# Low parts of six weight halves made by ScalarE and accumulating DMA instead of VectorE, with the engine orders rearranged

## The diff under test

The first six splits (QKV, output and adapter weights) stay as they are. For the two halves each of the gate, up and down weights, ScalarE still writes the high part and then also writes the negated high part into the low buffer; GpSimd then issues an accumulating DMA that adds the plain weight from memory to it, two transfers for each gate or up half and one for each down half. The readers wait for these transfers. The orders of TensorE, ScalarE and VectorE in the head and in all steps are set anew; of these only the head is shown, cut. One of two loads of the exp and ln table in ScalarE's head is dropped.

```diff
+        w_negated = sem("w_negated")
+        w_lo_in = [sem(f"w_lo_in{n}") for n in range(6)]
...
+        BY_DMA = [
+            (raw_gate[:, :, :, 0:P], gate_hi[:, :, :, 0:P], gate_lo[:, :, :, 0:P], gate_in, 16, gate_v[:, :, :, 0:P]),
+            (raw_up[:, :, :, 0:P], up_hi[:, :, :, 0:P], up_lo[:, :, :, 0:P], up_in, 16, up_v[:, :, :, 0:P]),
...
+            (raw_wd[1], wd_hi[:, 1], wd_lo[:, 1], wd_in, 32, wd_v[1]),
+        ]
+        GATE_0, UP_0, GATE_1, UP_1, DOWN_0, DOWN_1 = range(len(BY_DMA))
...
+            for n in range(len(BY_DMA)):
+                pool.wait_ge(w_negated, n + 1)
+                for k in range(KH if n < DOWN_0 else 1):
+                    lo, w = (part[:, k] if n < DOWN_0 else part for part in (BY_DMA[n][2], BY_DMA[n][5]))
+                    nc.gpsimd.dma_start(lo, w, accum_op=ALU.add).then_inc(w_lo_in[n], 16)
+
             add_to_x1(0)
...
                 if is_first(i) and j == 0:
-                    pe.wait_ge(w_ready, GATE_UP_SPLIT[m])
+                    pe.wait_ge(w_lo_in[GATE_1 if m else GATE_0], 16 * KH)
+                    pe.wait_ge(w_lo_in[UP_1 if m else UP_0], 16 * KH)
...
                 if is_first(i) and m == 0:
-                    pe.wait_ge(w_ready, ALL_SPLIT)
+                    pe.wait_ge(w_lo_in[DOWN_0], 16)
+                    pe.wait_ge(w_lo_in[DOWN_1], 16)
...
 TensorE's head:
                 project(1, "k0")
+                cond(2)
                 project(1, "q0")
-                cond(2)
                 project(1, "k1")
                 project(1, "q1")
                 project(1, "v0")
+                project(1, "v1")
                 out_proj(0)
-                project(1, "v1")
                 project(2, "k0")
+                project(2, "q0")
                 lora_in(0)
-                project(2, "q0")
+                project(2, "k1")
                 adapted(0)
-                project(2, "k1")
...
+            def high_and_negated(n):
+                raw, hi, lo, arrived, count, _ = BY_DMA[n]
+                act.wait_ge(arrived, count)
+                nc.scalar.copy(hi, raw)
+                nc.scalar.activation(lo, raw, ACT.Copy, scale=-1.0).then_inc(w_negated, 1)
...
 ScalarE's head:
                 attn_hi(0, 0)
-                split_weight(6)
+                split_weight(4)
                 attn_hi(0, 1)
-                phi_terms(1, 1)
+                split_weight(5)
+                high_and_negated(0)
                 phi_terms(1, 2)
+                phi_terms(1, 3)
                 x1_hi_part(0, 0)
                 x1_hi_part(0, 1)
...
+                phi_terms(2, 0)
+                high_and_negated(1)
+                high_and_negated(2)
                 xa_hi_part(0)
...
 VectorE's head:
                 k_scan(0, 0)
+                split_weight(2)
                 phi_sum(0, 1)
                 phi_sum(0, 2)
                 ratio_terms(0, 0)
                 k_scan(0, 1)
-                split_weight(2)
                 cond_lo(1)
...
-                split_weight(8)
...
-                split_weight(9)
...
-                split_weight(10)
...
-                split_weight(11)
```

More of the change, by code:

```diff
@@ L294, in adaln_attn_ffn @@
             (raw_lb, lb_hi[:], lb_lo[:], wproj_in, 48),
[L295 to L300, removed]
-        ]
-        QKV_SPLIT, OUT_SPLIT, PROJ_SPLIT, GATE_UP_SPLIT, ALL_SPLIT = 2, 3, 6, (8, 10), len(SPLITS)
+        ]
+        QKV_SPLIT, OUT_SPLIT, PROJ_SPLIT = 2, 3, 6
+        gate_v, up_v = (w.rearrange("(h p) j q -> p h j q", p=P) for w in (w_gate, w_up))
+        wd_v = w_down.rearrange("(m p) (j n) -> m p j n", p=P, j=MEMB)
+        BY_DMA = [
+            (raw_gate[:, :, :, 0:P], gate_hi[:, :, :, 0:P], gate_lo[:, :, :, 0:P], gate_in, 16, gate_v[:, :, :, 0:P]),
+            (raw_up[:, :, :, 0:P], up_hi[:, :, :, 0:P], up_lo[:, :, :, 0:P], up_in, 16, up_v[:, :, :, 0:P]),
+            (raw_gate[:, :, :, P:], gate_hi[:, :, :, P:], gate_lo[:, :, :, P:], gate_in, 16, gate_v[:, :, :, P:]),
+            (raw_up[:, :, :, P:], up_hi[:, :, :, P:], up_lo[:, :, :, P:], up_in, 16, up_v[:, :, :, P:]),
+            (raw_wd[0], wd_hi[:, 0], wd_lo[:, 0], wd_in, 32, wd_v[0]),
+            (raw_wd[1], wd_hi[:, 1], wd_lo[:, 1], wd_in, 32, wd_v[1]),
+        ]
+        GATE_0, UP_0, GATE_1, UP_1, DOWN_0, DOWN_1 = range(len(BY_DMA))
         def made(t, name):
@@ L966, in step_2 @@
                 guess_inverse(3)
-                cond_hi(4)
+                magnitude(1, 6)
                 silu_set()
                 silu_gate(2, 0)
+                cond_hi(4)
                 magnitude(1, 7)
+                magnitude(2, 0)
                 exp_ln_set()
@@ L980, in step_2 @@
                 silu_set()
+                silu_gate(2, 1)
+                sparse_hi_part(1, 1, 0)
+                sparse_hi_part(1, 1, 1)
+                silu_gate(2, 2)
+                attn_hi(3, 0)
+                attn_hi(3, 1)
                 silu_gate(2, 3)
-                sparse_hi_part(1, 1, 0)
-                magnitude(2, 0)
+                silu_gate(2, 4)
                 magnitude(2, 1)
@@ L1016, in step_3 @@
                 phi_terms(5, 0)
+                magnitude(3, 0)
                 phi_terms(5, 1)
+                silu_set()
+                silu_gate(3, 2)
+                exp_ln_set()
                 phi_terms(5, 2)
                 phi_terms(5, 3)
+                silu_set()
+                silu_gate(3, 3)
                 sparse_hi_part(2, 1, 0)
-                silu_set()
-                silu_gate(3, 2)
                 sparse_hi_part(2, 1, 1)
-                silu_gate(3, 3)
+                magnitude(3, 1)
+                magnitude(3, 2)
                 attn_hi(4, 0)
-                magnitude(3, 1)
                 attn_hi(4, 1)
-                magnitude(3, 2)
                 magnitude(3, 3)
                 silu_gate(3, 4)
+                x1_hi_part(4, 0)
+                x1_hi_part(4, 1)
+                sparse_hi_part(3, 0, 0)
                 silu_gate(3, 5)
                 silu_gate(3, 6)
-                x1_hi_part(4, 0)
-                x1_hi_part(4, 1)
+                down_out(2)
+                sparse_hi_part(3, 0, 1)
                 xa_hi_part(4)
                 magnitude(3, 4)
-                sparse_hi_part(3, 0, 0)
-                sparse_hi_part(3, 0, 1)
+                silu_gate(3, 7)
+                h2_hi_part(4, 0)
                 magnitude(3, 5)
-                silu_gate(3, 7)
-                down_out(2)
-                h2_hi_part(4, 0)
+                h2_hi_part(4, 1)
                 magnitude(3, 6)
-                h2_hi_part(4, 1)
                 magnitude(3, 7)
@@ L1056, in step @@
                 phi_terms(u, 1)
+                phi_terms(u, 2)
+                magnitude(i, 0)
+                phi_terms(u, 3)
                 silu_set()
                 silu_gate(i, 1)
-                exp_ln_set()
-                phi_terms(u, 2)
-                magnitude(i, 0)
                 sparse_hi_part(i - 1, 1, 0)
-                phi_terms(u, 3)
-                sparse_hi_part(i - 1, 1, 1)
-                silu_set()
                 silu_gate(i, 2)
                 silu_gate(i, 3)
+                magnitude(i, 1)
+                magnitude(i, 2)
+                sparse_hi_part(i - 1, 1, 1)
                 attn_hi(t, 0)
@@ L1096, in late_step @@
                 silu_gate(i, 1)
+                magnitude(i, 0)
                 attn_hi(t, 0)
                 attn_hi(t, 1)
+                magnitude(i, 1)
                 silu_gate(i, 2)
                 silu_gate(i, 3)
-                magnitude(i, 0)
+                magnitude(i, 2)
                 sparse_hi_part(i - 1, 1, 0)
-                magnitude(i, 1)
-                magnitude(i, 2)
                 sparse_hi_part(i - 1, 1, 1)
+                silu_gate(i, 4)
+                x1_hi_part(t, 0)
+                x1_hi_part(t, 1)
+                silu_gate(i, 5)
                 magnitude(i, 3)
-                silu_gate(i, 4)
-                silu_gate(i, 5)
-                x1_hi_part(t, 0)
                 magnitude(i, 4)
-                x1_hi_part(t, 1)
+                xa_hi_part(t)
                 down_out(i - 1)
                 magnitude(i, 5)
-                xa_hi_part(t)
+                sparse_hi_part(i, 0, 0)
                 silu_gate(i, 6)
-                sparse_hi_part(i, 0, 0)
                 sparse_hi_part(i, 0, 1)
+                h2_hi_part(t, 0)
+                silu_gate(i, 7)
+                h2_hi_part(t, 1)
                 magnitude(i, 6)
-                silu_gate(i, 7)
                 magnitude(i, 7)
-                h2_hi_part(t, 0)
-                h2_hi_part(t, 1)
             def last_step():
                 silu_gate(TILES - 1, 0)
+                magnitude(TILES - 1, 0)
                 sparse_hi_part(TILES - 2, 1, 0)
@@ L1190, in head @@
                 silu_gate(0, 1)
+                magnitude(0, 0)
+                silu_gate(0, 2)
+                silu_gate(0, 3)
```

(208 more changed lines are left out.)

119 lines of the change are left out of this document (49 added, 70 removed).

## The program it belongs to

```python
w = weights[conditions]; c = einsum('bct,bcd->bdt', x, w)
q, k, v = split(c @ W_qkv.T); q = elu(q) + 1; k = elu(k) + 1
out = q * cumsum(k * v) / (q * cumsum(k) + 1e-9)
x = x + (out @ W_out.T) * 16 ** -0.5
h = x @ W.T + ((x @ A[idx].T) @ B[idx].T) * s[idx]
h = silu(h @ w_gate) * (h @ w_up)
g = h in groups of 4; keep the 2 largest |g| of each group, zero the others
x = x + h_sparse @ w_down
```

## Baseline

| what | value |
| --- | --- |
| time, median of 3 | 428.81 us (428.41 to 429.39) |
| the profiled execution's own time, its span | 429.13 us, 427.3 us |
| TensorE, busy in the span | 418.1 us (98%) |
| VectorE, busy in the span | 390.0 us (91%) |
| ScalarE, busy in the span | 247.1 us (58%) |
| TensorE, VectorE, ScalarE from 20 to 40 us | 18.15, 19.50, 14.36 us |
| TensorE, VectorE, ScalarE from 40 to 60 us | 19.76, 19.64, 13.72 us |
| TensorE, VectorE, ScalarE from 60 to 80 us | 19.45, 19.93, 11.58 us |
| TensorE, VectorE, ScalarE from 80 to 420 us | 339.96, 321.38, 199.97 us |
| granted clock of TensorE, 10 to 16 us, 16 to 18 us, 18 us to 424 us | 0.50, 0.79, 1.00 |

### One profiled run, no edit

One profiled execution on the slowest core, in us unless ns is written; L12 is line 12 of the kernel. 1 busy time (PEld: TensorE's weight loads), 2 busy tenths in 40 slices (PEclk: granted clock), 3 DMA queues, 4 the chain that ended last, 5 costly groups with the idle time before them and its releaser, 6 DMA issues.

```text
span 427.3 us, 5315 instructions
## 1 busy us (share of the span) xinstructions
PE 418.1 (98%) x1930; PEld 344.5 (81%) x1930; DVE 390.0 (91%) x483; ACT 247.1 (58%) x369; POOL 15.7 (4%) x21
## 2 busy tenths in 40 slices
PE   7989999999999999999999999999999999999997
PEld 4777878888888888888888888888888888888885
DVE  2599999999999899999999998998999999978895
ACT  3577574556746694557634888267861846524440
POOL 6000000000010000100000100010000100100010
PEclk9799999999999999999999999999999999999999
DMA  5794000040003400204000340203004210210013
GB/s 144 209 364 158 32 0 2 0 151 3 0 2 49 154 2 0 38 13 155 2 0 1 55 149 2 72 26 51 0 2 147 29 23 0 23 28 0 2 14 85
DMA packets 18330, 23.35 MB, mean 55 GB/s; under 512 B 5616, under 2 KB 11296, under 8 KB 18304
## 3 DMA queue, kind: packets, MB, share of 16 engines
q1 hardware_dynamic: 15456, 17.98, 12.5%
q0 software_dynamic: 2144, 4.18, 6.4%
q10 hardware_dynamic: 704, 0.85, 0.7%
HBM read 14.68 MB, written 8.32 MB: 54 GB/s over the span
## 4 chain that ended last, share of the span: by engine, by line
PE 85%; DVE 0%; issue 0%; DVEq 0%
PE low_ps L453 15%; PE low_ps L454 15%; PE low_ps L455 15%; PE high_ps L453 13%; PE high_ps L454 13%; PE high_ps L455 13%; PE low_ps L473 2%; PE low_ps L637 1%; PE high_ps L637 1%; DVE y L1431 0%; DVEq L1430 0%; DVE phi L1259 0%
## 5 line engine op out<-in xcount | busy, mean ns | idle before, releaser
L893 ACT ACTIVATE silu<-low_ps 128x512 f32<-128x512 f32 x64 | 37.7, 595 | 29.4 <-PE low_ps L455 29.2
L453 PE MATMUL high_ps<-h_lo,up_hi 128*128 128x512 f32 x128 | 49.9, 390 | 0.6 <-DVE hid L1358 0.6
L453 PE MATMUL low_ps<-h_lo,gate_hi 128*128 128x512 f32 x128 | 50.4, 393 | 0.0
L454 PE MATMUL low_ps<-h_hi,gate_lo 128*128 128x512 f32 x128 | 49.8, 389 | 0.0
L455 PE MATMUL low_ps<-h_hi,gate_hi 128*128 128x512 f32 x128 | 49.8, 389 | 0.0
L454 PE MATMUL high_ps<-h_hi,up_lo 128*128 128x512 f32 x128 | 49.8, 389 | 0.0
L455 PE MATMUL high_ps<-h_hi,up_hi 128*128 128x512 f32 x128 | 49.8, 389 | 0.0
L1358 DVE TENSOR_TENSOR hid<-silu,high_ps 128x512 f32<-128x512 f32 x64 | 42.7, 678 | 3.3 <-PE high_ps L455 2.7
L453 PE MATMUL high_ps<-sparse,wd_hi 128*128 128x512 f32 x112 | 43.6, 389 | 0.0
L455 PE MATMUL high_ps<-sparse,wd_hi 128*128 128x512 f32 x112 | 43.6, 389 | 0.0
L454 PE MATMUL high_ps<-sparse,wd_lo 128*128 128x512 f32 x112 | 43.6, 389 | 0.0
(11 more groups left out here) (159 smaller groups left out, 890.7 us busy)
## 6 DMA issues: line engine op xcount, KB each, us to landing
xcol<-in_x_cols SPq DMA_DIRECT2D x8, 512.0 KB, 4.1
out_y<-x SPq DMA_DIRECT2D x7, 512.0 KB, 3.1
out_y<-y POOLq DMA_DIRECT2D x7, 512.0 KB, 6.0
xrow<-in_x_rows SPq DMA_DIRECT2D x6, 512.0 KB
hid<-in_w_gate SPq DMA_DIRECT2D x1, 1024.0 KB, 6.5
hid<-in_w_up SPq DMA_DIRECT2D x1, 1024.0 KB, 8.5
mag<-in_w_qkv ACTq DMA_DIRECT2D x1, 768.0 KB, 4.7
xrow<-in_x_rows SPq DMA_DIRECT2D x2, 256.0 KB, 5.1
```

The costliest lines, as they stand in the source:

```text
L453: nc.tensor.matmul(ps, w_hi, v_lo, start=start and n == 0, stop=False)
L454: nc.tensor.matmul(ps, w_lo, v_hi, start=False, stop=False)
L893: nc.scalar.activation(silu[:, b % 2], gate_ps[:, b % 2], ACT.Silu).then_inc(silu_made, 1)
```

## Forecast, written ahead of the run

The prediction took TensorE to bound the kernel, with only the head open. Three head waits, 0.6 + 0.3 + 0.2 = 1.1 us, taken from 428.8 us gave 427.7 us, range 426.6 to 429.4.

## On the chip

About level: a run takes 0.3% less time than it did.

The changed kernel takes 427.58 us (426.46 to 429.31, 21 runs) against 429.29 us (427.91 to 430.33, 21 runs) of the kernel before: a ratio of 0.997, with a 95% interval of 0.996 to 0.998. The first three of these 21 runs of the kernel before gave the 428.81 us that the forecast of 427.7 us starts from. The profiled execution took 427.79 us, its span is 426.0 us.

A forecast was written before the change was run, and what follows sets the result against it.

The forecast's parts named there:

- TensorE bounds the kernel and only the head is open: Whole kernel: TensorE has 339.96 us of work in the 340 us from 80 to 420 us; only head waits can go.
- The long wait ahead of the second tile stays: Head, before the second tile's first product: TensorE's 1.5 us wait should stay, the same VectorE operations standing ahead of it.
- The three small waits in the head, of 0.6, 0.3 and 0.2 us, go: Head: three of the four TensorE waits there should vanish with the change.
- Their price, 0.6 + 0.3 + 0.2 = 1.1 us: Head: the listed idle times of three TensorE waits, summed as the whole saving, 1.1 us.
- They lie behind removed subtractions, or before products that now come later: Head: the reason given why TensorE's waits of 0.6, 0.3 and 0.2 us should go.
- ScalarE has room for six negations of about 1.04 us each: Head: 6.2 us of negations added to ScalarE's queue, busy only 13.72 of 20 us from 40 to 60 us.
- The transfers just fit: First gate product: accumulating transfers released near 44 us land at 51 to 52 us, needed near 53.45 us.
- The other way that the prediction named: First gate product: transfers 4 us longer, wait some 3 us, time about 430.5 us; chance 0.16 for slower by over 0.2%.

## Review

### Why the prediction was right, and where it was not

**Main cause.** The kernel gained 1.7 us (427.58 against 429.29 us) because TensorE no longer stops three times in the head: before the first output projection, before the first adapter product and before the third up product. By the starts of its products these stops cost 1.93 us before the change, and 0.23 us are left of them. From the second tile's first product to the last float32 block TensorE took 391.36 us before and 389.73 us after. With the changed head and the old orders of all later steps it took 389.59 us, so the head holds all of it.

**That the time came within 0.2 us of the forecast is luck.** The forecast took a saving of 1.1 us off 428.81 us, the median of three runs. The kernel before takes 429.29 us in 21 runs, 0.5 us more, and the saving was 1.7 us, 0.6 us more. The two errors cancel.

**TensorE bounds the kernel and only the head is open: right.** From 80 to 420 us TensorE is busy for 339.98 of 340 us after the change too, and VectorE's freed time (317.8 us busy there instead of 321.4) is worth nothing.

**The long wait ahead of the second tile stays: right.** It was 1.5 us and is 1.3 us.

**The three small waits in the head, of 0.6, 0.3 and 0.2 us, go: right. Their price, 0.6 + 0.3 + 0.2 = 1.1 us: too small.** The sum took the idle time of the list of waits as the cost. The starts of the products show that they cost 0.86, 0.58 and 0.49 us, 1.93 us together, of which 0.23 us are left: 1.70 us, where 1.63 us were measured. The record of a product lasts 0.39 us and the next one normally starts 0.227 us after it, so a gap between records hides 0.16 us of each stop, and the first products behind a stop start 0.30 to 0.34 us apart. The Trainium skill, Perfetto Trace Analysis, Identifying the Most-Contended Engine, says that matmul busy time is no good measure of how close a kernel is to roofline, because matmuls are pipelined. The trace agrees as far as the gaps in that busy time are no measure of the loss either: 0.55 us of idle time cost 0.86 us.

**"They lie behind removed subtractions, or before products that now come later": this step failed for the wait before the third up product.** That wait was for VectorE's first hidden product (silu of the gate times up), which came after a subtraction and after the ratio (the division that ends the attention). In the kernel before:

```profile
55.15 1.21 DVE L1235 TENSOR_TENSOR gate_lo<-hid,gate_hi 128x1024 fp32r<-128x1024 f32 x1
56.59 1.22 DVE L1295 SCALAR_TENSOR_TENSOR bottoms<-bottoms,guess 128x1024 f32<-128x1024 f32 x1 [0.23 <-ACT guess L863]
...
60.23 0.68 DVE L1358 TENSOR_TENSOR hid<-silu,high_ps 128x512 f32<-128x512 f32 x1
```

The subtraction fills time in which VectorE would otherwise wait for ScalarE's guess, the first value of the inverse in the ratio: even behind it VectorE is idle for 0.23 us until the guess is there. With the transfers and the orders of before (one negation moved ahead, so that its transfer was in time), the subtraction was gone, VectorE was idle for 1.35 us at this place, the wait stayed at 0.56 us, and the kernel took 430.95 us, 0.5% more than before. The wait went because the change also lets the hidden product pass the ratio: with only these two swapped back the wait was 1.56 us and the kernel took 429.56 us, no faster than before. Whether the swap would do without VectorE's relief is not shown by a run of its own. With the new orders and all subtractions on VectorE the hidden product ended at 60.59 us instead of 57.67 us, and by an estimate from the product starts it was in time only because TensorE had lost 1.9 us at the adapter before. The two other waits went by the new orders, which put one more projection ahead of each of the two products: they were also gone with the new orders and all subtractions on VectorE.

**ScalarE has room for six negations of about 1.04 us each: right in size, but the room depends on the place.** They took 1.05 to 1.09 us each, and ScalarE was busy for 17.43 of the 20 us from 40 to 60 us. But under the old orders VectorE waited for ScalarE in the time that the subtractions had left, and TensorE's stop ahead of the first adapter product grew from 0.24 to 1.13 us.

**Neither part is enough.** The new orders with the subtractions on VectorE took 432.36 us: the subtractions made the adapter's low part late, TensorE waited 1.64 us for it, and it waited 0.79 us ahead of the fourth up product. The transfers with the orders of before took 430.95 us, or 439.91 us where one negation stood where a subtraction had been. The prediction treated relief and order as one thing that takes the waits away. As far as these runs show, the gain needs both: the orders take the waits away, and the relief keeps VectorE in time under them. No run put the subtractions at other places of the new orders, so it is not shown that no order without the transfers could do it.

**The transfers just fit: right.** The prediction placed the negation near 44 us, the landing at 51 to 52 us and the need at 53.45 us; the negation ended near 43.5 us, the landing came by an estimated 51.5 us, and the first gate product ran at 52.84 us without a wait. The other way that the prediction named, transfers that take 4 us longer than the 512 KB one, did not come: the medians were 6.0 and 7.2 us, against 6.2 us of that one. How a late transfer looks was seen where the negation of the up weights' second half ended at 65.24 us under the old orders: the product that needs it ran at 73.47 us, 8.2 us later, after 6.9 us of idle time, and a half clock behind it cost 2.05 us more.

### What to carry to other kernels

Price a wait on a full TensorE by the starts of the products around it, not by the idle time in the list of waits: here three stops listed with 1.1 us cost 1.9. Taking work off a full engine moves nothing by itself if its next operation waits for the engine that took the work over; look at what then stands first in its queue, and let an operation that TensorE needs pass one that waits. A low part that is made by copy, negation and an accumulating DMA was ready some 8 us after the negation here, where the subtraction itself takes 1.2 us, so each negation has to stand at least that far ahead of its first reader.

### What the hardware showed that was not expected

- An accumulating transfer of 256 KB took about as long as one of 512 KB: medians of 6.0 and 7.2 us for the up and gate halves, 6.2 us for the result tiles. The weight transfers were issued in pairs and overlapped, so how much of this is the size and how much the other transfers is not shown. While they ran, from 40 to 60 us, the DMA engines show a busy share of 1.02 at 158 GB/s (0.15 at 54 GB/s in the kernel before, without them); from 30 to 32 us, with plain loads, it is 1.03 at 422 GB/s. The Trainium skill, DMA: Bandwidth & Descriptors, Anatomy of one DMA — SWDGE (gpsimd) path, has a fit of 2.0 us plus the bytes over 436 GB/s for a DMA that GpSimd issues, which for 256 KB gives an estimate of 2.6 us; here the measurement decides.
- One idle stretch of 6.9 us of TensorE took the granted clock from 1.00 down to 0.50, so from the 2.4 to the 1.2 GHz level; when work began again at 73.47 us the products started every 0.43 us, until about 77.5 us. Shorter stops behind the second tile's first product, up to 1.64 us with the new orders and all subtractions on VectorE, left the clock at 1.00.
- The half-clock stretch at the start is not always of the same length. In the trace with the transfers under the old orders, one negation moved ahead, the mean granted clock is 0.996 and the clock is below 1.00 between 10 and 16 us; with the ratio put back it is 0.987, and the clock is below 1.00 between 8 and 20 us. The 21 runs of the changed kernel with a mean of 0.988, 0.992 and 0.995 took 428.42 to 429.31, 426.96 to 427.79 and 426.46 to 426.71 us. That spread is wider than the gain, which is why the traces are compared from the second tile on. Nine of these 21 runs have 0.988; of the 33 runs of the kernel before whose clock is known, five have 0.987. Whether the change makes the longer start more frequent is open. At a mean of 0.991 or 0.992 the medians are 427.32 us after and 429.08 us before.
